# Moving four heads' output weights and adding dummies around the first shift row, and folding the last exponentials' sums on VectorE

### What is the reference?

```
c_q = h_t @ W_DQ + b_DQ;  c_kv = h_t @ W_DKV + b_DKV
q_c = c_q @ W_UQ + b_UQ;  k_c = c_kv @ W_UK + b_UK;  v_c = c_kv @ W_UV + b_UV    # by head, 128 wide
q = concat(q_c, c_q @ W_QR + b_QR);  k = concat(k_c, h_t @ W_KR + b_KR)          # 32 more, k's shared by the heads
attn = softmax(q k^T / sqrt(160));  o = attn v_c
a = o @ W_O + b_O
x = layernorm(h_t + a)
out = layernorm(x + (silu(x Wg^T) * (x Wu^T)) Wd^T)
```

### Which lines change?

The first group of output weights moves from behind the scores of the first two steps to before the first score pieces of head 1, ahead of the first shift row; ScalarE's copy of them moves with it. One dummy matmul is put before the first shift row and one before the first scores. The query biases go into another PSUM bank and are made earlier; eight instead of six pieces of head 1 belong to step 0, and their places change. Near the end VectorE instead of GpSimd adds the halves of step 30, and it folds the halves of steps 30 and 31 once more, so that one product with ones instead of two is left for each. Eleven dummies instead of eight stand ahead of the FFN.

```diff
-    WARM_START, WARM_NORM = 11, 8
+    WARM_START, WARM_ROW, WARM_NORM = 11, 1, 11
...
-    counts = ([6, 4, 2] + [HP // STEPS] * NG)[:NG]
-    PRE = (2, 4)
+    counts = ([8, 2, 2] + [HP // STEPS] * NG)[:NG]
+    PRE = (2, 4, 6, 8)
...  GpSimd
-            for g in range(NG - 1):
+            for g in range(NG - 2):
                 add_halves(g)
...  ScalarE
             shift_row(0)
+            output_weights(0)
             act.wait_ge(val_ps, KT)
...
                     queries(2)
-                    output_weights(0)
                     output_weights(1)
...  VectorE
-                if n == 5:
+                if n == 3:
                     dve.wait_ge(u_ps, 1)
-                    nc.vector.tensor_scalar(u[:, :, :], ctx_ps[:, T:T + TILES]...
+                    nc.vector.tensor_scalar(u[:, :, :], misc[:, 0:TILES]...
...
-                    for n in pieces_at[0][PRE[0]:PRE[1]]:
+                    for n in pieces_at[0][PRE[0]:PRE[2]]:
                         maximum(n)
                     queries_lo(2)
...
+            def last_halves(g):
+                dve.wait_ge(pf_ok, g + 1)
+                dve.wait_ge(ones_ok, NG // 2 - 2)
+                nc.vector.tensor_tensor(p_half[g % 4][:, :], p_f[g % NP][:, 0:2 * T], p_f[g % NP][:, 2 * T:4 * T],
+                                        ALU.add).then_inc(last_half, 1)
+
+            last_halves(NG - 2)
+            dve.wait_ge(last_half, 1)
+            nc.vector.tensor_tensor(p_half[(NG - 2) % 4][:, 0:T], p_half[(NG - 2) % 4][:, 0:T], p_half[(NG - 2) % 4][:, T:2 * T],
+                                    ALU.add).then_inc(last_fold, 1)
             denominators(HEADS - 2)
-            dve.wait_ge(pf_ok, NG)
-            nc.vector.tensor_tensor(p_half[(NG - 1) % 4][:, :], p_f[(NG - 1) % NP][:, 0:2 * T], p_f[(NG - 1) % NP][:, 2 * T:4 * T],
-                                    ALU.add).then_inc(last_half, 1)
+            last_halves(NG - 1)
+            dve.wait_ge(last_half, 2)
+            nc.vector.tensor_tensor(p_half[(NG - 1) % 4][:, 0:T], p_half[(NG - 1) % 4][:, 0:T], p_half[(NG - 1) % 4][:, T:2 * T],
+                                    ALU.add).then_inc(last_fold, 1)
             add_context(HEADS - 2)
...  TensorE
-                    pe.wait_ge(half_ok, NG - 1)
-                    for half in range(2):
-                        sum_of(p_half[(NG - 2) % 4][:, half * T:(half + 1) * T], False, False)
+                    pe.wait_ge(last_fold, 1)
+                    sum_of(p_half[(NG - 2) % 4][:, 0:T], False, False)
...
             def last_sums():
-                pe.wait_ge(last_half, 1)
-                sum_of(p_half[(NG - 1) % 4][:, 0:T], False, False)
-                sum_of(p_half[(NG - 1) % 4][:, T:2 * T], False, True).then_inc(ones_ok, 1)
+                pe.wait_ge(last_fold, 2)
+                sum_of(p_half[(NG - 1) % 4][:, 0:T], False, True).then_inc(ones_ok, 1)
...
             piece(3)
+            pe.wait_ge(qlo_ok, 1)
+            query_biases()
             keys(3)
             piece(4)
             piece(5)
-            query_biases()
-            pe.wait_ge(qlo_ok, 1)
+            pe.wait_ge(u_ok, 1)
             queries(1)
             piece(6)
             piece(7)
+            pe.wait_ge(in_vw, 16)
+            output_weights(0, range(HEADS // 2))
+            for n in pieces_at[0][:PRE[0]]:
+                piece(n)
             pe.wait_ge(const, CONST_ALL)
             values(0)
             values(1)
-            for n in pieces_at[0][:PRE[0]]:
-                piece(n)
             pe.wait_ge(ident_ok, 1)
             pe.wait_ge(kf_ok, NC)
+            warm(bank(0), WARM_ROW)
             rows(0)
             values(2)
             values(3)
+            warm(bank(0), WARM_ROW)
             pe.wait_ge(filled, 4)
             scores(0)
...
             scores(1)
+            for n in pieces_at[0][PRE[1]:PRE[2]]:
+                piece(n)
             pe.wait_ge(qlo_ok, 2)
             queries(2)
-            pe.wait_ge(u_ok, 1)
-            pe.wait_ge(in_vw, 16)
-            output_weights(0, range(HEADS // 2))
             pe.wait_ge(wvo_ok, 1)
             output_weights(1, range(HEADS // 2))
+            for n in pieces_at[0][PRE[2]:PRE[3]]:
+                piece(n)
```

More of the change, by code:

```diff
@@ L188, in attention_ffn @@
         score_ok, pf_ok, pv_ok = sem("score_ok"), sem("pf_ok"), sem("pv_ok")
-        half_ok, fold_ok, last_half, ones_ok, sum_out = (
-            sem(n) for n in ("half_ok", "fold_ok", "last_half", "ones_ok", "sum_out"))
+        half_ok, fold_ok, last_half, last_fold, ones_ok, sum_out = (
+            sem(n) for n in ("half_ok", "fold_ok", "last_half", "last_fold", "ones_ok", "sum_out"))
         ctx_ok, outp_ok, den_ok, added = sem("ctx_ok"), sem("outp_ok"), sem("den_ok"), sem("added")
@@ L523, in _ @@
                 maximum(n)
-                if n == 5:
+                if n == 3:
                     dve.wait_ge(u_ps, 1)
-                    nc.vector.tensor_scalar(u[:, :, :], ctx_ps[:, T:T + TILES].rearrange("p (t h) -> p h t", h=HEADS),
+                    nc.vector.tensor_scalar(u[:, :, :], misc[:, 0:TILES].rearrange("p (t h) -> p h t", h=HEADS),
                                             2.0, None, ALU.mult).then_inc(u_ok, 1)
@@ L557, in _ @@
                                             ALU.subtract).then_inc(wffn_lo_ok, 1)
-                pieces = pieces_at[g][PRE[1] if g == 0 else 0:]
+                pieces = pieces_at[g][PRE[2] if g == 0 else 0:]
                 if s == SHIFT_STEP and hd + 1 < HEADS:
@@ L643, in query_biases @@
                 for t in range(TT):
-                    last = nc.tensor.matmul(ctx_ps[:, T + t * HEADS:T + (t + 1) * HEADS], cq[:, t * P:(t + 1) * P],
+                    last = nc.tensor.matmul(misc[:, t * HEADS:(t + 1) * HEADS], cq[:, t * P:(t + 1) * P],
                                             uw[:, :], start=True, stop=True)
@@ L835, in _ @@
                     queries(queries_in(g))
-                for n in pieces_at[g][PRE[1] if g == 0 else 0:]:
+                for n in pieces_at[g][PRE[3] if g == 0 else 0:]:
                     piece(n)
```

### What does the profiler show before the change?

One profiled execution on the slowest core, in us unless ns is written; L12 is line 12 of the kernel. 1 busy time (PEld: TensorE's weight loads), 2 busy tenths in 40 slices (PEclk: granted clock), 3 DMA queues, 4 the chain that ended last, 5 costly groups with the idle time before them and its releaser, 6 DMA issues.

```text
span 119.3 us, 2285 instructions; the slowest of 8 cores (115.8 to 119.3 us)
## 1 busy us (share of the span) xinstructions
PE 108.9 (91%) x846; PEld 76.4 (64%) x846; DVE 66.4 (56%) x156; ACT 56.4 (47%) x88; POOL 67.7 (57%) x78
## 2 busy tenths in 40 slices
PE   6999979989799999999999999999999999986830
PEld 2254549858557758678496786877858776732830
DVE  5106883410767894589859849549657102415452
ACT  3145743442316446465445744646545657720400
POOL 2135597069134866964767967696486688402010
PEclk9999985555899999999999999999999999999999
DMA  3999500000000000000000000000000000000001
GB/s 101 201 307 300 193 2 5 28 0 0 0 0 0 0 5 0 0 3 5 3 3 0 5 0 0 0 0 5 0 0 5 0 0 0 5 0 0 0 0 44
DMA packets 2094, 3.65 MB, mean 31 GB/s; under 512 B 257, under 2 KB 1123, under 8 KB 2084
## 3 DMA queue, kind: packets, MB, share of 16 engines
q1 hardware_dynamic: 1896, 3.21, 9.4%
q10 hardware_dynamic: 188, 0.30, 0.8%
HBM read 3.14 MB, written 0.13 MB: 27 GB/s over the span
## 4 chain that ended last, share of the span: by engine, by line
PE 84%; issue 7%; DVE 5%; ACT 1%; POOLq 1%; POOL 1%; DVEq 0%
PE score L695 16%; PE mscore L663 14%; PE ctx_ps L709 14%; PE score L696 14%; PE ctx_ps L704 7%; PE mscore L608 4%; PE ctx_ps L637 3%; DVE mx_part L446 3%; PE misc L757 3%; PE score L616 2%; PE misc L623 2%; PE misc L670 1%; PE misc L763 1%; PE score L630 1%; POOLq L82 1%
## 5 line engine op out<-in xcount | busy, mean ns | idle before, releaser
L446 DVE TENSOR_REDUCE mx_part<-mscore 128x1 f32<-128x512 f32 x64 | 41.1, 684 | 23.6 <-PE mscore L663 23.4
L322 POOL TENSOR_TENSOR p_half<-p_f 128x512 f32<-128x512 f32 x31 | 40.9, 1319 | 21.0 <-ACT p_f L413 16.7
L413 ACT ACTIVATE p_f<-score 128x1024 f32<-128x1024 f32 x32 | 32.8, 1026 | 19.6 <-PE score L696 19.6
L695 PE MATMUL score<-q_hl,k_hi 128*128 128x256 f32 x128 | 35.9, 309 | 0.0
L696 PE MATMUL score<-q_hm,k_lo 65*128 65x256 f32 x128 | 34.0, 294 | 0.0
L695 PEld LDWEIGHTS score<-q_hl,k_hi 128*128 128x128 f32 x128 | 25.8, 202 | 3.8 <-issue 2.5
L696 PEld LDWEIGHTS score<-q_hm,k_lo 65*128 65x128 f32 x128 | 25.9, 202 | 0.5
L663 PE MATMUL mscore<-k_hi,q_hh 128*128 128x512 f32 x64 | 24.2, 442 | 1.1 <-DVE mx_part L446 0.6
L704 PE MATMUL ctx_ps<-p_f,vals 128*32 128x256 f32 x256 | 24.1, 384 | 0.0
L709 PE MATMUL ctx_ps<-p_half,ones 128*1 128x256 f32 x68 | 17.3, 378 | 0.0
L663 PEld LDWEIGHTS mscore<-k_hi,q_hh 128*128 128x128 f32 x64 | 11.2, 199 | 6.0 <-issue 5.3
(11 more groups left out here) (105 smaller groups left out, 110.1 us busy)
## 6 DMA issues: line engine op xcount, KB each, us to landing
xT_sb<-in_xT SPq DMA_DIRECT2D x4, 256.0 KB, 6.3
vw_sb<-in_vw SPq DMA_DIRECT2D x1, 900.0 KB, 8.8
wint<-in_ffw SPq DMA_DIRECT2D x1, 576.0 KB, 11.1
qw_sb<-in_qw ACTq DMA_DIRECT2D x1, 264.0 KB, 3.3
resid<-in_x SPq DMA_DIRECT2D x1, 128.0 KB, 9.1
out<-resid SPq DMA_DIRECT2D x2, 64.0 KB, 1.6
wq_parts<-wq_lo SPq DMA_DIRECT2D x1, 82.5 KB
latw_sb<-in_latw SPq DMA_DIRECT2D x1, 81.5 KB, 3.1
```

The source lines that it names most:

```text
L322: nc.gpsimd.tensor_tensor(p_half[g % 4][:, :], p_f[g % NP][:, 0:2 * T], p_f[g % NP][:, 2 * T:4 * T], ALU.add).then_inc(half_ok, 1)
L413: nc.scalar.activation(p_f[g % NP][:, :], score[g % 2][:, :], ACT.Exp, scale=SCALE).then_inc(pf_ok, 1)
L446: nc.vector.reduce_max(mx_part[:, hd * TT + t, c:c + 1], bank(4 + n % 2), AX.X).then_inc(piece_max, 1)
L695: nc.tensor.matmul(o, k_hi2[:, kt], q_hl[:, head_cols(hd)], start=True, stop=False)
```

### How long did it take before?

| | |
|---|---|
| time, median of 3 | 121.32 us (120.91 to 121.43) |
| profiled execution: time / span of its slowest core | 121.23 us / 119.3 us (core 5) |
| spans of the other cores | 115.8 to 119.3 us |
| TensorE busy, and its share of the chain that ended last | 108.9 us (91%), 84% |
| VectorE, ScalarE, GpSimd busy | 66.4 us (56%), 56.4 us (47%), 67.7 us (57%) |
| score pieces' maxima, 64 on VectorE (L446) | 41.1 us |
| halves of the exponentials, 31 on GpSimd (L322) | 40.9 us, 1319 ns each |

### Faster or slower?

The kernel now needs 6.3% less time.

The kernel after takes 113.52 us (median of 4 runs, 113.41 to 113.59) against 121.19 us before (120.91 to 121.43): a ratio of 0.9367, 95% interval 0.9343 to 0.9391. It is 7.7 us faster. The prediction had the direction, but 4.9 us of gain and a range that went down to 114.0 us only.

A forecast was written before the change was run, and what follows sets the result against it. The prediction took TensorE to bound the kernel, and its granted clock where the change acts. Its sum was 3.5 + 1.5 - 0.4 + 0.3 = 4.9 us off 121.3, so 116.4 us, range 114.0 to 119.8.

The forecast's parts named there:

- The clock will hold because the weights fill the thin stretch: Around the first shift row: the moved weights nearly fill TensorE's idle time, so its granted clock was expected to hold.
- The clock is worth 5.0 us (3.5 + 1.5): Core 5 loses its 3.5 us behind core 0 and some 1.5 us more from low stretches before 22 us.
- The moved weights only cost, 0.4 us ahead of the shift row: First shift row: weights worth about 1.0 us enter roughly 0.7 us idle time; 0.4 us later, both dummies counted.
- The folds are worth 0.3 us: Near the end: two folds on DVE save one of the last two sums, less the fold's wait, about 0.3 us.
- Three more dummies by the FFN cost nothing: By the FFN: three added dummies fall where TensorE waits for the norm, and cost nothing.

### Why was the prediction wrong in its size?

What moved the time, in one sum for the slowest core: of 7.7 us, 5.4 came from TensorE's clock, which no longer falls from 2.4 to 1.2 GHz (granted clock 1.00 to 0.50) behind the first shift row, 1.8 from the weights' leaving their old place, about 0.7 from the rest of the new order, most of it the score pieces, 0.7 from the folds, and about 0.9 went to a first shift row that is 0.7 us later and to a start that happened to be 0.27 us later in that core. The main cause is the clock. It shows by two runs: with five dummies put in place of the moved weights, and the weights back in their old place, the clock stayed at 1.00 in all cores and the kernel took 115.35 us; with the weights back and no such dummies the clock fell in six of eight cores and it took 118.16 us, and 117.13 us at the fastest. How much it is worth shows in the kernel before with six dummies added: in the cores where the clock was 1.00 there, 12.0 us passed from the first to the second shift row, against 17.43 us in the slowest core of before.

- **The clock will hold because the weights fill the thin stretch: right.** In 14 to 18 us TensorE was busy 3.31 of 4 us in before, and the clock fell; it is 3.87 in after, and it stayed. That is no threshold: in after with the weights back, one core lost the clock with 3.47 of 4 us there, and two kept it with 3.46. Why cores differ in this stays open. The dummies on both sides of the shift row, which the change also brings, have no part in it: without them the kernel took 113.34 us at the same clock.
- **The clock is worth 5.0 us (3.5 + 1.5): 5.4 measured, and near it partly by luck.** The 1.5 us stood for the low stretch that core 0 too had before 22 us, and 1.4 was measured (13.36 us between its first two shift rows, against 12.0 us at full clock). The 3.5 us, the difference of the spans of cores 5 and 0, were taken for the rest of the early clock's effect. That difference mixes three things. Between the shift rows core 0 was 4.1 us faster. It had also started 0.95 us earlier (first key copy at 7.60 against 8.55 us), which the change doesn't touch. And it lost 1.6 us of its lead in a second low stretch in the FFN, which core 5 had not (10.76 against 9.13 us from the cast of the norm to the end). The last two offset each other but for 0.7 us. The mean clocks hid this: the 9 us of low level that they give for core 0 hold the FFN's stretch and 2.2 us behind TensorE's last matmul. Core 0's windows of before show both low stretches:

```profile
18.00:20.00 2.00, 2.00 (x9) 1.81 (x9) 0.79 (x2) 1.02 (x1) 1.19 (x2) 0.50 0.03 8
20.00:22.00 2.00, 2.00 (x10) 1.44 (x8) 0.50 (x1) 0.65 (x1) 0.00 (x0) 0.64 0.14 42
...
108.00:110.00 2.00, 2.00 (x12) 2.00 (x11) 0.75 (x2) 0.38 (x1) 0.00 (x0) 0.50 0.00 0
```

  From the first to the second shift row it was 13.36 us in core 0 against 17.43 us in core 5; these 4.1 us and the 1.4 are the 5.4 that the clock was worth, within rounding.
- **The moved weights only cost, 0.4 us ahead of the shift row: the step that failed.** It priced the weights in their new place and forgot to take them out of the old one. There they stood on the path at full clock too: the group's 1.1 us and TensorE's wait of 0.68 us for ScalarE's copy of it, because the second group goes into the same bank. The profile of before shows that wait. Measured: with dummies in the weights' new place and the weights in the old one 11.33 us passed between the shift rows against 9.53 in after, 1.8 us, and the kernel took 115.35 us, 1.83 us more. The cost ahead of the row was 0.68 us, 0.3 more than forecast.
- **The pieces' new places weren't priced.** At full clock the order of before took 12.0 us between the shift rows, that of after with the weights back 11.33 us: 0.7 us. Most of it is the pieces. Before has four of them (each leaves one record, though its data are 32 bits wide) behind the scores of the third step, and TensorE waits 0.64 us there for one of VectorE's maxima: in core 5, whose clock was back by then, 2.27 us passed from the first of them to what follows (31.22 to 33.49 us). After with the weights back has two there, which take 0.85 us in a core at full clock, and the other two ahead of the query products, 0.84 us: 0.58 us less. The rest isn't parted, as the two kernels also differ in the query biases.
- **The folds are worth 0.3 us: mis-sized.** With the tail of before put back into after, the stretch from the last exponential to the cast of the norm goes from 6.30 to 6.98 us. The prediction's text spoke of a saving in each of the last two steps, but its sum counted one, taken from the last step. The sum of step 30 wasn't hidden: in the traces the product that follows it starts 0.44 us earlier after the last exponential. The last step gives the other 0.24 us, two records of 0.215 us less the wait for the fold.
- **Three more dummies by the FFN cost nothing: they do more, they hold the clock there.** With eight instead of eleven the kernel takes 114.90 us, as the clock then falls in the FFN in three of eight cores. In before this touched only cores that had lost less time earlier, so it didn't show in the metric. With all cores level, the slowest is whichever loses the clock.

The forecast was 116.4 us, with a range down to 114.0; the weights' old place (1.8 us) and the rest of the new order (0.7 us), neither of which was counted, take that sum to 113.9.

The Trainium skill, in "TensorE: Matmul & The Clock Gate", section "A second HAM failure mode: psum-queue depth-cycling", tells of a kernel in which TensorE idles only very briefly between groups of matmuls, often enough that its clock goes back and forth between the two levels. The traces here agree in so far as the clock fell without a long idle time: the longest single one from 14 us to the fall was 0.46 us in the slowest core of before, and the clock went to 0.50 all the same. It didn't go back and forth in that stretch: it fell once, at about 17.2 us, and came back once, at about 30.8 us.

### What carries over to other kernels?

Where cores of one program differ in span and in mean granted clock, look by stretch where each lost its clock, and when each started, before subtracting one from the other: here two cores had lost it in different places, and one had started 0.95 us earlier. When work is moved to fill idle time, price three things: what it costs in the new place, what it gives back in the old one, waits included, and what the engine's clock does for everything behind it. Where filler stands matters: five dummies right ahead of the shift row, behind the idle time, came too late in four of eight cores, in three of them 0.8 us or more after the fall; five of them in an earlier place held the clock in all eight.

### What did the runs show of the hardware?

- A fallen clock can stay low though TensorE's rows leave hardly a gap: in core 5 of before it was 0.50 in every 2 us stretch from 18 to 30 us, with TensorE busy 2.00 of 2 us in all but one of them (1.32). In core 0 of the same execution it was back at 1.00 by 22 us.
- In the same execution of one kernel the clock falls in some cores and not in others: in the kernel before with six dummies, two cores had a mean clock of 1.000 and 113.2 and 113.9 us, one had 0.945 and 119.3 us.
- All eight cores kept a granted clock of 1.00 from 14 to 98 us in the kernel after, with TensorE busy 82.9 to 83.5 of 84 us. The Trainium skill's page "TensorE: Matmul & The Clock Gate", section "What's actually happening", says that the clock is set by how busy TensorE has recently been. This stretch agrees; the half-clock stretch of the first point, busy by its rows all the same, doesn't show it.
- A product with a single column of ones, 256 columns long in 32-bit data, starts a record every 0.215 us when it stands alone (four records in 1.03 us, the last 0.38 long), as often as among the products with the values, where three other records share the same time.
